# Layer 3's gather in a four-layer graph network: codes by broadcast loads, one-hots two groups ahead, messages kept in four PSUM banks

## What was changed

`load_side` also turns the codes with TensorE against the identity, 35 tiles of 128 columns, copies them to SBUF with ScalarE, and stores them in a new table in memory, one row of 128 codes per column. `layer3_gather` no longer spreads codes by matmuls: SyncE loads each group's 1,024 codes from that table, broadcast to all 128 partitions, as bf16 into four SBUF buffers. One-hots have four buffers and are made two groups ahead. The gathered rows have four PSUM banks; weighing and the first subtraction work in place there, ScalarE reads them there, and the second subtraction moves from GpSimd to DVE, one group late. GpSimd only scatters.

```diff
 # load_side
+        def _(pe):
+            pe.wait_ge(codes_ready, 1)
+            for n in range(-(-TILES // 4)):
+                if n >= 2:
+                    pe.wait_ge(kept, n - 1)
+                for k in range(4 * n, min(4 * n + 4, TILES)):
+                    m = min(P, NG * G - k * P)
+                    last = pe.matmul(ps[0:m, n % 2, k % 4, :], lhsT=r.dcode[:, k * P:k * P + m], rhs=r.ident16[:, :], start=True, stop=True)
+                last.then_inc(made, 1)
...
+            sp.wait_ge(kept, -(-TILES // 4))
+            sp.dma_start(d.dst_codes[0:FULL * P, :].rearrange("(k m) p -> m k p", m=P), turned[:, 0:FULL, :]).then_inc(stored, 16)
+            sp.dma_start(d.dst_codes[FULL * P:, :], turned[0:LAST, FULL, :]).then_inc(stored, 16)
+            sp.wait_ge(stored, 32)
...
 # layer3_gather
-        hot, rows, msg = sb("hot", [P, 2, G * P], BF16), sb("rows", [P, 4, G, 3, H], BF16), sb("msg", [P, 2, G, H])
-        codes = ctx.enter_context(nc.psum_tensor("g3codes", [P, 2, 1024], F32))
-        got = ctx.enter_context(nc.psum_tensor("g3got", [P, 2, 512], F32))
+        hot, rows = sb("hot", [P, 4, G * P], BF16), sb("rows", [P, 4, G, 3, H], BF16)
+        idx, codes = sb("idx", [P, 4], I32), sb("codes", [P, 4, G * P], BF16)
+        got = ctx.enter_context(nc.psum_tensor("g3got", [P, 4, 512], F32))
+        # SyncE
+            codes_v = d.dst_codes.rearrange("(g b) p -> g (b p)", b=G)
+            with sp.Fori(0, NG // 4) as i:
+                for q in range(4):
+                    sp.wait_ge(hot_ready, i * 4 + (q + 1))
+                    sp.dma_start(codes[:, q, :], codes_v[bass.ds(i * 4 + q, 1), :].to_broadcast([P, G * P])).then_inc(landed[q], 16)
         # TensorE
-            def codes_of(g, u):
-                pe.wait_ge(hot_ready, g + 1)
-                for b in range(G):
-                    last = spread_code(pe, codes[:, u, b * P:(b + 1) * P], r.dcode[:, bass.ds(g * G + b, 1)], r.ident16)
-                last.then_inc(spread, 1)
-                pe.wait_ge(hot_ready, g + 3)
-                pe.wait_ge(weighed, g + 1)
+                pe.wait_ge(hot_ready, g + 5)
+                pe.wait_ge(split, g + 1)
         # DVE
+            def onehot(i, q):
+                v.wait_ge(landed[q], i * 16 + 16)
+                v.wait_ge(made, i * 4 + (q + 1))
+                v.tensor_scalar(hot[:, q, :], codes[:, q, :], r.part1[:, :], None, ALU.is_equal).then_inc(hot_ready, 1)
+            msg = got[:, :, 0:G * H].rearrange("p q (b f) -> p q b f", f=H)
+            def weigh(g, q):
+                v.wait_ge(made, g + 5)
+                v.tensor_tensor(msg[:, q, :, :], msg[:, q, :, :], bc(r.w8[:, bass.ds(g * G, G)].unsqueeze(2), 2, H), ALU.mult).then_inc(weighed, 1)
+            def drop_high(g, q):
+                v.wait_ge(high, g + 1)
+                v.tensor_tensor(msg[:, q, :, :], msg[:, q, :, :], rows[:, q, :, 0, :], ALU.subtract).then_inc(left, 1)
+            def drop_mid(g, q):
+                v.wait_ge(mid, g + 1)
+                v.tensor_tensor(rows[:, q, :, 2, :], msg[:, q, :, :], rows[:, q, :, 1, :], ALU.subtract).then_inc(split, 1)
...
+                    weigh(g, q)
+                    if not (last and q >= 2):
+                        onehot(i + (q + 2) // 4, (q + 2) % 4)
+                    if not (first and q == 0):
+                        drop_mid(g - 1, (q - 1) % 4)
+                    wait_again(v, moved[q], i, 16)
+                    v.tensor_scalar(idx[:, q:q + 1], r.sidx[:, bass.ds(g, 1)], 0.0, None, ALU.add).then_inc(idx_ready, 1)
+                    drop_high(g, q)
         # GpSimd
-                    gp.wait_ge(mid, i * 4 + (q + 1))
-                    gp.tensor_tensor(rows[:, q, :, 2, :], msg[:, q % 2, :, :], rows[:, q, :, 1, :], ALU.subtract).then_inc(split, 1)
-                    gp.wait_ge(split, i * 4 + (q + 3))
+                    gp.wait_ge(split, i * 4 + (q + 5))
```

More of the change, by code:

```diff
@@ L1834, in load_side @@
     d, r = c.d, c.r
+    TILES = -(-NG * G // P)
+    FULL = NG * G // P
+    LAST = NG * G - FULL * P
     with (
@@ L1838, in load_side @@
         nc.sbuf_tensor("ls_rank", [P, NG // 4, 4], I32) as rank_i,
+        nc.sbuf_tensor("ls_turned", [P, TILES, P], BF16) as turned,
+        nc.psum_tensor("ls_ps", [P, 2, 4, P], F32) as ps,
         nc.Block() as block,
     ):
-        ld, it, dv = sem("ls_loaded"), sem("ls_iota"), sem("ls_dve")
+        ld, it, dv, codes_ready, made, kept, stored = (sem("ls_" + n) for n in ("loaded", "iota", "dve", "codes_ready", "made", "kept", "stored"))
         @block.sync
@@ L1846, in _ @@
             sp.wait_ge(ld, 16)
+            sp.wait_ge(kept, -(-TILES // 4))
+            sp.dma_start(d.dst_codes[0:FULL * P, :].rearrange("(k m) p -> m k p", m=P), turned[:, 0:FULL, :]).then_inc(stored, 16)
+            sp.dma_start(d.dst_codes[FULL * P:, :], turned[0:LAST, FULL, :]).then_inc(stored, 16)
+            sp.wait_ge(stored, 32)
+        @block.tensor
+        def _(pe):
[7 more added lines that the diff above has]
+                last.then_inc(made, 1)
+        @block.scalar
+        def _(act):
+            for n in range(-(-TILES // 4)):
+                k = min(4, TILES - 4 * n)
+                act.wait_ge(made, n + 1)
+                if k == 4:
+                    act.activation(turned[:, 4 * n:4 * n + 4, :], ps[:, n % 2, :, :], ACT.Copy).then_inc(kept, 1)
+                else:
+                    full = min(k, FULL - 4 * n)
+                    if full:
+                        act.activation(turned[:, 4 * n:4 * n + full, :], ps[:, n % 2, 0:full, :], ACT.Copy)
+                    act.activation(turned[0:LAST, FULL, :], ps[0:LAST, n % 2, full, :], ACT.Copy).then_inc(kept, 1)
         @block.gpsimd
@@ L1859, in _ @@
             step(v.tensor_copy(r.dcode[:, 0:NG * G].rearrange("p (g b) -> p g b", b=G), side[:, :, G:2 * G]))
+            v.sem_inc(codes_ready, 1)
             step(v.memset(r.dcode[:, NG * G:], 0.0))
@@ L1978, in layer3_gather @@
         sb = lambda n, s, t=F32: ctx.enter_context(nc.sbuf_tensor("g3" + n, s, t))
-        hot, rows, msg = sb("hot", [P, 2, G * P], BF16), sb("rows", [P, 4, G, 3, H], BF16), sb("msg", [P, 2, G, H])
-        idx = sb("idx", [P, 4], I32)
-        codes = ctx.enter_context(nc.psum_tensor("g3codes", [P, 2, 1024], F32))
-        got = ctx.enter_context(nc.psum_tensor("g3got", [P, 2, 512], F32))
-        (spread, hot_ready, made, weighed, high, left, mid, split, idx_ready, go, pe_go) = (
-            sem("g3_" + n) for n in ("spread", "hot_ready", "made", "weighed", "high", "left", "mid", "split", "idx_ready", "go", "pe_go"))
@@ L1985, in layer3_gather @@
-        moved = [sem(f"g3_moved{q}") for q in range(4)]
-        block = ctx.enter_context(nc.Block())
+        hot, rows = sb("hot", [P, 4, G * P], BF16), sb("rows", [P, 4, G, 3, H], BF16)
+        idx, codes = sb("idx", [P, 4], I32), sb("codes", [P, 4, G * P], BF16)
+        got = ctx.enter_context(nc.psum_tensor("g3got", [P, 4, 512], F32))
+        (hot_ready, made, weighed, high, left, mid, split, idx_ready, go, pe_go) = (
+            sem("g3_" + n) for n in ("hot_ready", "made", "weighed", "high", "left", "mid", "split", "idx_ready", "go", "pe_go"))
@@ new lines, in layer3_gather, with _ @@
+        moved, landed = [sem(f"g3_moved{q}") for q in range(4)], [sem(f"g3_landed{q}") for q in range(4)]
+        block = ctx.enter_context(nc.Block())
+        @block.sync
+        def _(sp):
+            codes_v = d.dst_codes.rearrange("(g b) p -> g (b p)", b=G)
[3 more added lines that the diff above has]
+                    sp.dma_start(codes[:, q, :], codes_v[bass.ds(i * 4 + q, 1), :].to_broadcast([P, G * P])).then_inc(landed[q], 16)
+            for q in range(4):
+                sp.wait_ge(landed[q], 16 * (NG // 4))
@@ L1988, in _ @@
         @block.tensor
         def _(pe):
-            pe.sem_inc(hot_ready, 2)
-            def codes_of(g, u):
-                pe.wait_ge(hot_ready, g + 1)
-                for b in range(G):
-                    last = spread_code(pe, codes[:, u, b * P:(b + 1) * P], r.dcode[:, bass.ds(g * G + b, 1)], r.ident16)
-                last.then_inc(spread, 1)
-            def gather(g, u, off):
-                pe.wait_ge(hot_ready, g + 3)
-                pe.wait_ge(weighed, g + 1)
+            pe.sem_inc(hot_ready, 4)
@@ L2001, in gather @@
+            def gather(g, q, off):
+                pe.wait_ge(hot_ready, g + 5)
+                pe.wait_ge(split, g + 1)
                 for b in range(G):
                     for k in range(3):
-                        last = pe.matmul(got[:, u, b * H:(b + 1) * H], lhsT=hot[:, u, b * P:(b + 1) * P],
+                        last = pe.matmul(got[:, q, b * H:(b + 1) * H], lhsT=hot[:, q, b * P:(b + 1) * P],
                                          rhs=r.table_flat[:, bass.ds(off + k * H, H)], start=k == 0, stop=k == 2)
@@ L2005, in gather @@
                 last.then_inc(made, 1)
-            codes_of(0, 0)
             with pe.Fori(0, NG // Q) as i:
```

(37 more changed lines are left out.)

## The program it belongs to

```python
dst = edge_index[0]; src = edge_index[1]
hs = h[src]
outs = []
for r in range(4):
    w = jnp.where(edge_relation == r, norm_vals, 0.0)
    outs.append(segment_sum(hs * w[:, None], dst, num_segments=12500))
return jnp.concatenate(outs, axis=1) @ W + b
```

## Where the time went without the edit

| what | us |
|---|---|
| median of 3 runs | 17352.95 (17351.4 to 17355.74) |
| the profiled execution | 17363.56 |
| its span in the profile | 17361.5 |
| TensorE matmul busy | 10833.4 (62%) |
| DVE busy | 10139.8 (58%) |
| GpSimd busy | 9968.3 (57%) |
| ScalarE busy | 5082.5 (29%) |
| gather of layer 3, first one-hots to last scatter | 13507.4 to about 15388 |

### One profiled run, no edit

The page is one execution under the profiler, slowest core; times in us unless marked ns, Lnnn a source line. Parts: engine busy times, 40 slices in busy tenths (PEclk is TensorE's granted clock), DMA queues, the critical chain, the costliest instruction groups (busy, mean ns, idle before and its releaser), DMA issues. The chain is left out here.

```text
span 17361.5 us, 353632 instructions
## 1 busy us (share of the span) xinstructions
PE 10833.4 (62%) x110431; PEld 8141.4 (47%) x110434; DVE 10139.8 (58%) x24683; ACT 5082.5 (29%) x9307; POOL 9968.3 (57%) x10359
## 2 busy tenths in 40 slices
PE   4888889999814444444443333388565566666667
PEld 3766666666512222222222333366455455556666
DVE  3222233333246666666665777677677766689997
ACT  1555533333201111111111555366200233321222
POOL 2777766666457777777776444255200455556564
PEclk9999999999955555555555555599655555579998
DMA  3444433333233333333332333244555122223332
GB/s 109 153 148 146 154 127 124 124 124 124 94 79 123 121 122 123 123 123 123 123 123 98 109 109 109 59 155 158 146 158 151 75 88 88 87 86 91 91 91 65
DMA packets 844998, 2006.20 MB, mean 116 GB/s; under 512 B 263701, under 2 KB 281077, under 8 KB 827278
## 3 DMA queue, kind: packets, MB, share of 16 engines
q1 hardware_dynamic: 410230, 923.88, 17.6%
q0 software_dynamic: 313120, 589.46, 11.3%
q10 hardware_dynamic: 121592, 492.18, 7.7%
HBM read 920.56 MB, written 1084.26 MB: 115 GB/s over the span
## 5 line engine op out<-in xcount | busy, mean ns | idle before, releaser
L1353 POOL DMA_INDIRECT records_dram<-e1rec,e1slot x3125 | 3405.1, 1090 | 989.3 <-issue 950.4
L652 POOL DMA_INDIRECT g0ring<-rows_dram,g0idx x3125 | 3015.1, 965 | 1594.1 <-issue 932.5
L1308 PE MATMUL e1gp<-e1w,e1hidden 97*128 97x96 f32 x3126 | 786.2, 433 | 2147.2 <-DVEq L1405 1936.4
L1308 PEld LDWEIGHTS e1gp<-e1w,e1hidden 97*128 97x128 f32 x3126 | 695.6, 327 | 2779.1 <-issue 2142.5
L2127 DVE TENSOR_SCALAR t3hot<-r_iota,t3small 128x512 bf16<-128x512 bf16 x4448 | 1741.0, 460 | 19.9
L908 DVE SCALAR_TENSOR_TENSOR g0state<-g0state,g0flag,g0ring 128x48 f32<-128x48 f32 x3125 | 840.9, 269 | 1442.7 <-DMA g0ring<-rows_dram,g0idx 1352.6
L2114 PE MATMUL t3ps<-t3ring,t3hot 128*128 128x144 bf16 x17792 | 1210.7, 227 | 628.5 <-DVE t3hot L2127 628.5
L2164 POOL TENSOR_TENSOR acc<-acc,t3part 128x192 f32 x1668 | 1083.4, 649 | 751.6 <-ACT t3part L2148 548.3
L2114 PEld LDWEIGHTS t3ps<-t3ring,t3hot 128*128 128x128 bf16 x17792 | 1108.1, 98 | 731.0 <-DVE t3hot L2127 731.0
L2067 POOL TENSOR_TENSOR g3rows<-g3msg,g3rows 128x384 bf16<-128x384 f32 x556 | 505.5, 909 | 1523.4 <-ACT g3rows L2057 1522.9
L896 DVE TENSOR_REDUCE r_pos<-g0ps 128x392 f32 (+1 forms) x784 | 444.2, 567 | 1480.7 <-PE g0ps L864 1480.7
(11 more groups left out here) (398 smaller groups left out, 26979.5 us busy)
## 6 DMA issues: line engine op xcount, KB each, us to landing
records_dram<-g0zero ACTq DMA_DIRECT2D x128, 1320.5 KB
s1ring<-records_dram SPq DMA_DIRECT2D x139, 1216.0 KB, 7.0
granules_dram<-e1zero ACTq DMA_DIRECT2D x128, 1251.0 KB, 6.9
t2ring<-granules_dram SPq DMA_DIRECT2D x556, 288.0 KB, 2.8
t3ring<-granules_dram SPq DMA_DIRECT2D x556, 288.0 KB, 2.8
spread_dram<-g0zero ACTq DMA_DIRECT2D x130, 1012.5 KB
e1spread<-spread_dram SPq DMA_DIRECT2D x130, 972.0 KB
state_dram<-g0state SPq DMA_DIRECT2D x130, 576.0 KB
```

The source lines that it names most:

```text
L652: gp.indirect_dma_start(ring[:, s, b, :], None, d.rows0, bass.IndirectOffsetOnAxis(ap=idx[:, s, b:b + 1], axis=0)).then_inc(gathered[s], 16)
L1308: last = pe.matmul(gp_ps[q][:, m * 2 * H:(m + 1) * 2 * H], lhsT=hidden[:, q, m * P:(m + 1) * P], rhs=w2[:, :], start=True, stop=True)
L1353: gp.indirect_dma_start(d.records, bass.IndirectOffsetOnAxis(ap=slot[:, s, b:b + 1], axis=0), rec[:, s, b, :], None).then_inc(scattered[s] ...
```

## Forecast, written ahead of the run

DVE's own order of work was to bound layer 3's gather: 2.05 us plus 0.10 makes 2.15 us, 1,195 us for 556 groups; about 681 us saved, 12 us added, so 16,684 us (16,560 to 16,890, 8 times in 10).

## On the chip

The edit saved 4.2% of the run time.

The changed kernel takes 16630.05 us, median of 4 runs (16626.28 to 16632.5), against 17354.29 us before (17351.4 to 17355.74): ratio 0.9583, 95% interval [0.9569, 0.9597], or 724 us less. The profiled execution took 16632.5 us with a span of 16630.8 us. Some executions of these kernels are about 80 us longer, nearly all of it in layer 3's sum; of the kernels under The experiments the profiled executions of the first, second and fourth are such (their one-hots of that sum span 1,883 us in place of 1,806), so only their gathers are read.

What follows compares the result with a forecast made beforehand.

Steps and rivals of the forecast that it cites:

- The mechanism: Layer 3's gather: one-hots two groups ahead and four PSUM banks free weighing from waiting on TensorE; stage gives back about 681 us.
- DVE's sum: Layer 3's gather, per group: weighing 0.48, one-hots 0.55, index 0.06, dropping high and middle parts 0.48 each; 2.05 us.
- the allowance on top of it: Layer 3's gather: 0.10 us a group added for loop turns and semaphores, making 2.15 us.
- The ring is cut, and DVE's own order of work bounds the group: Layer 3's gather: weighing, next one-hots, gather, next weighing held a group at 3.38 us; afterwards DVE's work bounds it, 2.15 us.
- 0.55 us of DVE's time for one-hots of 1,024 bf16 codes: Layer 3's gather: one-hot comparison reading bf16 from SBUF, estimated from 342 ns for 512 columns in the next stage.
- queueing can add waits: Layer 3's gather: transfers, though below 2.15 us a group, might add waits by queueing; no size given.
- 1.7 us of the DMA engines' time per group for storing and loading: Layer 3's gather: storing about 0.78 us plus loading 262 KB of codes 0.93 us a group, below 2.15.
- the way to a slower end that the forecast named: Layer 3's gather: store and broadcast load limited to 158 GB/s, 557 KB taking 3.53 us a group; about 17,450 us.
- 12 us for turning and storing the codes: Before layer 3's gather: turning the codes and storing them in memory costs an estimated 12 us.

Runs made afterwards that it cites:

- first: The changed kernel with one-hots made one group ahead instead of two: 16954.22 us (ratio 0.9769).
- second: The changed kernel with codes of the first four groups loaded once and reused, no later loads: 16519.51 us (ratio 0.9519).
- fourth: The changed kernel with the second subtraction back on GpSimd ahead of its scatter, the first writing to SBUF: 17042.6 us (ratio 0.9818).

## Review

### Why the prediction was right, and which of its terms were off

The forecast was 16,684 us (16,560 to 16,890); the kernel takes 16,630 us. The mechanism held; two terms of the sum were mis-sized, in opposite directions. DVE's sum was forecast 0.20 us a group too long and the allowance on top of it 0.11 us too short, so part of the closeness is that they offset each other: 2.15 us against 2.06 makes some 50 of the 54 us by which the forecast was high. With only the first or only the second of them put right, the forecast would have been 16,573 or 16,745 us, still in its range.

**Main cause, shown.** Before, a group took 3.37 us because weighing, the next one-hots, the gather and the next weighing formed a ring with no engine full. The change opens that ring, takes the subtraction off GpSimd, whose own order of work (0.92 us of subtraction, some 0.85 until the scatter starts, 0.97 of scatter) would hold a group at 2.77 us, and makes the comparison cheap, without which DVE, with the subtraction added, would need 2.64 us. Now DVE's own order of work sets the group: 1.85 us undisturbed, 2.06 on average. Over 556 groups the 1.31 us saved are about 728 us, and the whole kernel measured 724 us less. Each of the three parts is needed for it. With one-hots only one ahead the ring came back at 2.65 us a group and cost 324 us; with codes in PSUM DVE needed 2.64 us, busy 900 of 900 us, and the kernel lost 323; with the second subtraction on GpSimd, GpSimd needed 2.77 us, and it lost 413. These losses add up to more than the whole gain, as walls do that stand one behind the other. Look-ahead alone (codes in PSUM and the subtraction on GpSimd again) gave 313 us over the kernel before, and cheap one-hots alone (one ahead, the subtraction on GpSimd again) 316; both ended at GpSimd's 2.77 us. The four PSUM banks and the weighing in place were kept in both, so their own share is not shown. Moving the subtraction alone was not run; that the ring with long comparisons would still hold it is argued, not shown.

**The ring is cut, and DVE's own order of work bounds the group: right.** DVE went from 67% to 92% busy in the stage, and TensorE now waits for it.

**0.55 us of DVE's time for one-hots of 1,024 bf16 codes: too much.** The forecast scaled it up from 342 ns for 512 columns. The instruction measured 478 ns, and the distance to the next one 0.40 us. Doubling the columns added 136 ns, so by these two rows, if the time grows evenly with the columns, about 206 of the 342 ns do not depend on length. The undisturbed sum is 1.85 us, not 2.05: 0.15 of the difference is this term, and weighing and the two subtractions, put at 0.48 us each, were 0.46 to 0.47. The Trainium skill, VectorE: DVE Perf Modes, section "The perf-mode tier table", lists this kind of operation at four times the base rate for bf16 in SBUF and no more than twice with an operand in PSUM. The trace agrees on the first, by an estimate: from PSUM as float the same comparison took 1.27 us, and less the same 0.21 us that is 1.07 us, about four times the 272 ns that are left of 478.

**0.10 us a group for loop turns and semaphores: too little, and the wrong name.** The mean is 0.21 us above the sum, and it is transfers: with the codes loaded only once and the rest of the work the same, the group fell to 1.86 us, which leaves 0.01 us for loop turns and semaphores, and the time fell by 111 us; ScalarE's waits for late scatters went from 198 to 4 in 900 us. The forecast did see it come ("queueing can add waits") but gave it no term.

**1.7 us of the DMA engines' time per group for storing and loading: right.** The engines were busy 0.82 of 2.06 us, which is 1.69 us. And the way to a slower end that the forecast named, a limit of 158 GB/s for store and load together, did not come: the stage moved 267 GB/s. The busiest slice of the page before was what that kernel had asked for, no ceiling.

**12 us for turning and storing the codes: right.** From the last one-hots of layer 2's gather to the first of its sum passed 78.4 us before and 88.4 us after, 10 us more. What lies ahead of that was 18 us shorter in the changed kernel's profiled execution, mostly in layer 0, whose code the change does not touch; the profiled execution of before was itself 9 us longer than the median, and in the experiments that part was 7 to 18 us shorter than in it, with the same code. Why it varies was not pursued.

### What to carry to other kernels

When no engine is full, write down the ring that closes, and then the sum of every engine's work per turn: opening the ring is worth only the way to the next wall, the longest time per group that any engine's work or another ring then needs, and here three walls at 2.64 to 2.77 us had to go together to reach 2.06. Test such a change by undoing one part at a time; the two parts that were tried alone looked like gains of 313 and 316 us and hid the rest. A term scaled from a shorter instruction should be split into fixed and per-column time first, and transfers that come to 80% of the DMA engines' time deserve a term for late landings.

### What the runs showed of the hardware that was not expected

A bf16 comparison on DVE that takes 0.48 us by itself was held up by GpSimd's elementwise subtraction: with the subtraction on GpSimd its median was 1.68 us. It ended 0.29 us behind the subtraction's end, both where it had started some 0.4 to 0.6 us ahead of the subtraction (one-hots two groups ahead) and where it had started some 0.6 us into it (one group ahead, median duration 0.59 us). From PSUM, as float, it stayed at 1.27 us beside the same subtraction. The Trainium skill, SBUF — State Buffer, section "Who interferes with whom", says that DVE in its two-port modes and GpSimd lock one pair of SBUF ports for a whole instruction and the later one waits. The trace agrees that one waits for the other's end; but with one-hots two groups ahead the comparison had started first by the records (by 0.62 us in one group) and still was the one to wait, which stays open. GpSimd's scatter did not hold it up: side by side with scatter instructions of 0.97 us in the changed kernel, its median stayed at 478 ns.

About 0.85 us passed between a subtraction on GpSimd and the scatter that it fed, in the kernel before and in the three with the subtraction put back: there GpSimd sits idle for it, and a pair of 0.92 and 0.97 us costs 2.77 us. Behind DVE's subtraction the changed kernel shows much the same, 0.89 us (14002.36 to 14003.25), so it is not a matter of two instructions on one engine; but there it is no idle time that each group must add, since it can run beside the scatter before: two scatters have followed each other with as little as 0.30 us between them.
